# ScalarE takes the pyramid's odd rows and one of two right halves in the woven steps

**Profile.** One profiled execution on the slowest core, in us unless ns is written; L12 is line 12 of the kernel. 1 busy time (PEld: TensorE's weight loads), 2 busy tenths in 40 slices (PEclk: granted clock), 3 DMA queues, 4 the chain that ended last, 5 costly groups with the idle time before them and its releaser, 6 DMA issues.

```text
span 1133.1 us, 28049 instructions
## 1 busy us (share of the span) xinstructions
PE 1016.2 (90%) x11330; PEld 919.6 (81%) x11330; DVE 950.9 (84%) x2130; ACT 620.4 (55%) x1271; POOL 317.0 (28%) x212
## 2 busy tenths in 40 slices
PE   0699999999999999999796999899989999899665
PEld 0699999999899999999785888687768877777443
DVE  7488868878688858997796788899999999999985
ACT  5333362325523362215463777677777777787664
POOL 0244014430344014430230444323323232233000
PEclk9999999999999999998897999999999999999999
DMA  9665088614874099500007000003444333441244
GB/s 385 254 240 175 1 326 325 232 48 185 347 257 144 1 364 342 183 0 1 1 2 297 1 1 2 1 10 104 149 150 131 138 128 129 146 150 75 112 186 185
DMA packets 27452, 167.40 MB, mean 148 GB/s; under 512 B 3168, under 2 KB 3296, under 8 KB 11872
## 3 DMA queue, kind: packets, MB, share of 16 engines
q1 hardware_dynamic: 23904, 141.04, 34.2%
q10 hardware_dynamic: 3456, 25.17, 5.4%
HBM read 107.47 MB, written 58.72 MB: 147 GB/s over the span
## 4 chain that ended last, share of the span: by engine, by line
PE 52%; DVE 36%; ACT 6%; issue 4%; DMA 1%; POOL 1%; SPq 0%; DVEq 0%; ACTq 0%
PE ps L388 9%; PE ps L389 9%; PE ps L390 9%; PE ps L417 6%; DVE conv_mem L1166 4%; DVE x L1171 4%; PE ps L526 4%; DVE x L1162 4%; PE ps L538 4%; DVE work L1217 3%; DVE work L1223 3%; DVE x L1249 3%; DVE x L1235 2%; PE ps L551 2%; DVE bst L863 2%
## 5 line engine op out<-in xcount | busy, mean ns | idle before, releaser
L388 PE MATMUL ps<-Whi,conv_mem 128*128 128x128 f16 x2048 | 344.7, 219 | 9.0 <-DVE conv_mem L949 6.6
L389 PE MATMUL ps<-Wlo,conv_mem 128*128 128x128 f16 x2048 | 344.6, 219 | 0.0
L390 PE MATMUL ps<-Whi,conv_mem 128*128 128x128 f16 x2048 | 344.6, 219 | 0.0
L847 POOL TENSOR_TENSOR conv_mem<-x,conv_mem 128x512 f16<-128x512 f32 x128 | 148.5, 1160 | 311.9 <-ACT conv_mem L738 311.9
L388 PEld LDWEIGHTS ps<-Whi,conv_mem 128*128 128x128 f16 x2048 | 201.0, 98 | 9.6 <-DVE conv_mem L949 6.8
L389 PEld LDWEIGHTS ps<-Wlo,conv_mem 128*128 128x128 f16 x2048 | 201.0, 98 | 0.0
L390 PEld LDWEIGHTS ps<-Whi,conv_mem 128*128 128x128 f16 x2048 | 201.0, 98 | 0.0
L827 POOL TENSOR_TENSOR conv_mem<-conv_mem 128x1161 f16<-128x1161 f32 x31 | 71.9, 2320 | 235.7 <-ACT conv_mem L640 197.2
L526 PE MATMUL ps<-cst,work 128*128 128x256 f32 x512 | 137.0, 391 | 0.0
L538 PE MATMUL ps<-boxm,conv_mem 128*128 128x256 f16 x1024 | 133.6, 274 | 0.0
L971 DVE SCALAR_TENSOR_TENSOR x<-ps,small,x 128x1024 f32<-128x1024 f32 x64 | 82.1, 1283 | 53.8 <-PE ps L390 53.6
(11 more groups left out here) (213 smaller groups left out, 1905.5 us busy)
## 6 DMA issues: line engine op xcount, KB each, us to landing
x<-x_pairs SPq DMA_DIRECT2D x32, 1024.0 KB, 6.4
out<-x SPq DMA_DIRECT2D x32, 1024.0 KB, 4.9
x_dram<-x ACTq DMA_DIRECT2D x24, 1024.0 KB, 7.7
x<-x_dram SPq DMA_DIRECT2D x24, 1024.0 KB, 6.4
conv_mem<-x_blocks SPq DMA_DIRECT2D x32, 580.5 KB, 3.8
work<-x_blocks SPq DMA_DIRECT2D x32, 580.5 KB, 3.9
x<-coeff SPq DMA_DIRECT2D x8, 1024.0 KB, 8.3
cst<-const SPq DMA_DIRECT2D x1, 1282.0 KB, 22.0
```

What stands on the lines that cost most here:

```text
L388: mm(o, xh, Whi[:, d, :], start=d == 0, stop=False)
L389: mm(o, xh, Wlo[:, d, :], start=False, stop=False)
L390: last = mm(o, xl, Whi[:, d, :], start=False, stop=d == 3)
L847: gp.tensor_tensor(xlo[n % 4].rearrange("p r w -> p (r w)"), X[1 - n // C % 2][:, n % C, :, :].rearrange("p r w -> p (r w)"), xhi[n % 4].r ...
```

**Starting point.**

| what | value |
|---|---|
| median of 3 runs | 1135.93 us (1134.86 to 1136.7) |
| the profiled execution | 1134.86 us, span 1133.1 us |
| granted TensorE clock, mean of the span | 0.982 of full speed |
| busy over the span | PE 1016.2, DVE 950.9, ACT 620.4, POOL 317.0 us |
| busy in 800 to 880 us (woven steps) | PE 74.64, DVE 78.82, ACT 60.00 of 80 us |
| busy in 1085 to 1133 us (last groups) | PE 28.14, DVE 31.77, ACT 27.28 of 48 us |

**Task.**

```python
x = x + _L0_conv_ref(_gn(x), L0_conv_weight, L0_conv_bias)        # 3x3 conv, 32 -> 32 channels
x = x + _L1_conv_ref(_gn(x), coeff_real, coeff_imag, proj)        # rfftn, 32x32 modes mixed, irfftn
x = x + _L2_conv_ref(_gn(x))                                      # 17x17 box filter, zero padded
x = x + _L3_conv_ref(_gn(x))                                      # wavelet pyramid, 3 levels

# the pyramid, per level: of the top left (H/2^l, W/2^l) region
approx = conv(temp, outer([.25, .5, .25], [.25, .5, .25]), padding='SAME')
down = approx[:, :, ::2, ::2]
result = result.at[:, :, :sh // 2, :sw // 2].set(down)            # the rest of result stays the input
```

**Patch.** DVE's `odd_rows` (a copy of 64x512 f32 for each group, at lag 6) is removed; ACT makes the copy right behind `first_out`, at lag 5. For the groups of the first three images, DVE updates one of the two right halves (128x512 f32) instead of two, and ACT updates the other at lag 6, by a new stage. The store of the group waits for both.

```diff
@@ the stores (SyncE)
                 sp.wait_ge(S["right_added"], m + 1)
+                sp.wait_ge(S["right_half"], min(m + 1, 8 * (B - 1)))
@@ ScalarE, end of first_out(m)
                 last.then_inc(S["l1_ready"], 1)
 
+                act.wait_ge(S["l1_ready"], m + 1)
+                act.activation(R[m % 3], L1[m % 3][64:P], ACT.Copy).then_inc(S["l1_placed"], 1)
+
@@ ScalarE, new stage
+            def right_half(m):
+                gi = 2 * (m % 8) + 1
+                act.wait_ge(S["uw_ready"], m + 1)
+                xo = X[1 - m // 8 % 2][:, 2 * gi:2 * gi + 2, :, 128:W].rearrange("p c r w -> p (c r) w")
+                act.activation(xo, xo, ident, bias=norms[m // 8 % 2][:, 3, gi:gi + 1], scale=norms[m // 8 % 2][:, 2, gi:gi + 1]
+                               ).then_inc(S["right_half"], 1)
@@ ScalarE, in a step: behind first_out, second_out, third_out and left, ahead of square, sums_high, high
+                m = group_at(n, 6)
+                if m is not None and m < 8 * (B - 1):
+                    right_half(m)
@@ VectorE, right(m)
-                for gi in range(2 * g, 2 * g + 2):
+
+                for gi in range(2 * g, 2 * g + (1 if k < B - 1 else 2)):
                     xo = X[1 - k % 2][:, 2 * gi:2 * gi + 2, :, 128:W].rearrange("p c r w -> p (c r) w")
                     last = v.tensor_scalar(xo, xo, norms[k % 2][:, 2, gi:gi + 1], norms[k % 2][:, 3, gi:gi + 1], ALU.mult, ALU.add)
                 last.then_inc(S["right_added"], 1)
-
-            def odd_rows(m):
-                dve.wait_ge(S["l1_ready"], m + 1)
-                if m >= 3:
-                    dve.wait_ge(S["wave_added"], m - 2)
-                v.tensor_copy(R[m % 3], L1[m % 3][64:P]).then_inc(S["l1_placed"], 1)
@@ VectorE, in a step
-                for lag, stage in ((0, columns_start), (1, columns_end), (2, right), (6, odd_rows), (11, pyramid_add)):
+                for lag, stage in ((0, columns_start), (1, columns_end), (2, right), (11, pyramid_add)):
```

More of the change, by code:

```diff
@@ L240, in build @@
                  "xhi_ready xlo_ready box1_done thi_ready tlo_ready box2_done box_added box_counted "
-                 "u_started u_summed uw_ready rows1_done l1_ready l1_placed low2_done l2_ready l2_placed low3_done l3_placed wave_added right_added left_added")
+                 "u_started u_summed uw_ready rows1_done l1_ready l1_placed low2_done l2_ready l2_placed low3_done l3_placed wave_added right_added right_half left_added")
         S = {n: sem(n) for n in names.split()}
```

**Effect.** Faster: a run takes 1.4% less time than it did.

| | median us | runs | span us |
|---|---|---|---|
| before | 1135.93 | 3 (1134.86 to 1136.7) | 1133.1 |
| after | 1121.11 | 3 (1120.27 to 1121.35) | 1118.5 |

The medians of this table are 14.8 us apart, 1.3%. The ratio on record is 0.9863, with a 95% interval from 0.9849 to 0.9877. It is that to 1136.68 us, the median of the 7 runs of the kernel before that were made beside the experiments, and is worth 15.6 us. The time left the woven steps. The first `spec_add` of the loop stands at 618.9 us in both traces; the last one moved from 1050.06 to 1035.92 us, 14.14 us earlier; from there to the end of the span it is 83.04 us before and 82.58 us after.

What follows compares the result with a forecast made beforehand. The prediction took DVE to bound the woven steps, with ACT's eviction and then PE limiting the gain: 0.42 us a group for 24 woven groups, 10 us, nothing for the last 8, so 1135.9 - 10 = 1126 us, range 1119 to 1132.

Steps and rivals of the forecast that it cites:

- DVE bounds the woven steps: Woven steps from 800 us on: DVE sets the pace, busy 78.82 of 80 us, with the chain of waits through its instructions.
- Taking the half and the copy away shortens DVE by 1.14 us: DVE's step with both right halves and odd rows: one half (0.72) and the copy (0.42) go, 1.14 us a group.
- The half was priced at 0.72: DVE's right halves: both take 1.45 us, and taking one away was claimed to save 0.72 us a group.
- ACT's eviction moves out and takes part of it back, 0.57 us in the step of the right halves and 0.2 in the other: ACT's L745 before DVE's L1166: DVE gains about 0.57 of 1.14 us with the right halves, loses about 0.2 at first_out.
- an estimate of 0.7 us: Odd-row copy on ACT in the step of first_out: 0.7 us with its wait, moving L745's end to 816.4.
- Nothing else changes in a group, 0.42 us: Each woven group: a gain of 0.35 to 0.5 us is left, taken as 0.42 us.
- 24 groups gain: Woven groups: 0.42 us gained in each of 24, 10 us in all.
- The last 8 groups give nothing: Last 8 groups, without box steps: DVE busy only 31.77 of 48 us, its copy waits for ACT; no gain taken.
- a loop between ACT and PE: Last 8 groups: two pyramid levels back and forth between ACT and PE look like the bound; nothing taken for them.
- PE (TensorE) would soon stop a larger gain: Woven groups: PE waits for DVE only 0.74 us a group, so it would stop a larger gain soon after.

**Why the prediction was right, and which of its steps missed.**

The forecast was 1126 us, 10 us less, in a range from 1119 to 1132; measured were 1121.11 us, 14.8 us less. **The main cause of the gain: VectorE (DVE) set the pace of the woven groups, and in a steady one DVE was relieved of 1.29 us, of which 1.04 us is work and 0.25 us time spent standing beside GpSimd's split. 0.75 us of that went into later starts behind ScalarE (ACT), and another 0.25 us was won because the later start moved DVE away from the split. That leaves 0.78 us a group.** In a steady group, on DVE, from start to start:

| stretch | before | after | difference |
|---|---|---|---|
| step of `first_out` (the pyramid's first level): `spec_add` to `sums_low` | 0.66 | 0.98 | +0.32, ACT has the copy ahead of its eviction |
| right halves (and copy) to the next `spec_add` | 1.94 | 0.65 | -1.29 |
| that `spec_add` to `sums_low` | 0.66 | 1.09 | +0.43, ACT has the right half ahead of its eviction |
| pyramid adds to the next `spec_add` | 1.78 | 1.53 | -0.25, less of GpSimd's split beside them |
| group | 14.92 | 14.14 | -0.78 (the parts: -0.79) |

In 16 of the 24 groups the period fell by 0.77 to 0.79 us, 12.5 us together. The stretch from the loop's first to its last `spec_add` shrank by 14.2 us. Of the other 1.7 us, 0.76 us lie in the first four steps, ahead of any woven group, and so are not the change's; the rest lies around the changes of image and in the last steps.

- *DVE bounds the woven steps:* right. With the right half alone moved the kernel took 1127.85 us, and with the copy alone moved 1127.37 us, against 1136.68 us.
- *Taking the half and the copy away shortens DVE by 1.14 us:* mis-sized in both directions. The half was priced at 0.72, half of the row of 1.45 us that holds both. But 0.45 us of that row was DVE standing until GpSimd's split ended: one half alone took 1.00 us, and moving the other gained 0.46 us a group. Moving the copy alone gained 0.83 us there for its 0.42, since DVE came later and met less of the split. Together they gave 1.29 us. Where no split lies beside them, these operations take 1.50 us to the next `spec_add` for both halves and the copy (807.79 to 809.29 us in the kernel with the split cut) and 0.46 us for one half (829.77 to 830.23 us in the kernel after): 1.04 us is work, and the other 0.25 us is less of the split.
- *ACT's eviction moves out and takes part of it back, 0.57 us in the step of the right halves and 0.2 in the other:* right in mechanism, and right in sum, since 0.43 and 0.32 us were taken back, 0.75 against 0.77. The copy, an estimate of 0.7 us, held ACT up for 0.80 us. Left was 1.29 - 0.75 = 0.54 us, against the 0.35 to 0.5 us that I had said, because more had been taken away.
- *Nothing else changes in a group, 0.42 us:* this is the step that failed; 0.78 us was measured. The forecast had no term for GpSimd, whose split accounts for 0.25 us at the right halves and as much at the pyramid adds, 0.50 us of the 0.78. The pyramid adds went from 1.86 to 1.59 us because DVE, held up by ACT, reached them later in the split. With the second right half left out, which takes that wait away, they were at 1.86 us again; with the split cut to 32 columns they took 1.28 us, and the pyramid's two column passes on DVE 1.23 and 1.21 us instead of 1.79 and 1.78 us.
- *24 groups gain:* 16 gained in full. At 0.42 us these would have given 6.7 us, so counting 24 covered part of what the missing term left out. That the time fell inside the range is in part luck.
- *The last 8 groups give nothing:* right; 83.04 us before and 82.58 us after from the last `spec_add` to the end. The forecast named a loop between ACT and PE, and took nothing for it. The chain of waits of the kernel after bears it out, its pieces 6.13 us apart, as before (1079.06 and 1085.19 us for the same piece):

```profile
1063.78 1.03 ACT work L763 x2
1064.85 0.72 PE ps L570 x2
...
1069.91 1.03 ACT work L763 x2
1070.98 0.72 PE ps L570 x2
```

DVE's update of both right halves came every 4.7 us there for a while (1070.11, 1074.81 us), ahead of the 6.13 us of the loop, and then waited; the end did not move for it.

The parts do not add up: 8.8 and 9.3 us are 18.1 us, and together they gave 15.6 us against the same runs of the kernel before. The intervals of these times, some 2 us each way, would not show that alone; the steady groups do, with 0.46 + 0.50 = 0.96 against 0.78 us, 2.9 us in 16 groups. Only with both parts moved does DVE arrive ahead of ACT in the step of the right halves: its start 0.43 us later costs more than the 0.25 us that it saves in the add. That PE (TensorE) would soon stop a larger gain was not put to a test by itself; PE's waits for DVE's `box_add` fell from 0.74 to 0.5 us a group, and it was busy for 78.52 of 80 us where cutting GpSimd's split brought the group to 13.68 us.

**What to carry to other kernels.**

A duration in a row is not always work. Compare an operation with the same one in a stretch where the other engines are idle: 1.45 against 1.00 us and 1.86 against 1.29 us said ahead of any run that a piece of DVE's time here was no work. That it was standing beside GpSimd's split took the kernel with the split cut to show, and such a piece doesn't halve with the work. When you take work off an engine that sets the pace, follow where its next instructions then land against the others, stage by stage; and move two things only after asking whether the engine that takes them has its slack in the same step.

**What the runs showed of the hardware.**

DVE's extra time beside GpSimd's tensor-tensor split, in the rows of the steady groups, follows the overlap one to one, less 0.14 to 0.15 us for the pyramid adds and 0.26 us for the scale and bias:

| DVE operation | no split beside it | 0.45 us over it | 0.71 to 0.72 us over it |
|---|---|---|---|
| both pyramid adds, 64x512 f32 each | 1.29 | 1.59 | 1.86 |
| one right half, 128x512 f32 | 0.54 | 0.73 | 0.99 to 1.00 |
| both right halves | 1.00 | 1.19 | 1.45 |

GpSimd's split started first each time and kept its 1.16 us: DVE alone paid. The Trainium skill, SBUF — State Buffer, section Who interferes with whom, has this as an exclusive lock on a port pair that the two engines share, taken by DVE instructions with two SBUF inputs or in a two-port mode, with the later one blocked. The table agrees with it but for the 0.14 to 0.26 us: the pyramid adds grew by 0.57 us where 0.72 us of the split lay over them. The same section says that ScalarE never waits on anyone there; the right half took ACT 0.80 us with GpSimd's split beside it (813.98 us), as long as its left halves (0.80 to 0.82 us in the last groups, where GpSimd is idle), and the trace agrees.
